# Two long attentions and the stage behind each: transposing and dividing the heads inside the attention

**Profile.** One profiled execution on the slowest core, in us unless ns is written; L12 is line 12 of the kernel. 1 busy time (PEld: TensorE's weight loads), 2 busy tenths in 40 slices (PEclk: granted clock), 3 DMA queues, 4 the chain that ended last, 5 costly groups with the idle time before them and its releaser, 6 DMA issues. The chain is left out here.

```text
span 1937.1 us, 58036 instructions
## 1 busy us (share of the span) xinstructions
PE 1713.7 (88%) x23064; PEld 1088.1 (56%) x23064; DVE 1419.4 (73%) x2880; ACT 1283.1 (66%) x2917; POOL 848.3 (44%) x1296
## 2 busy tenths in 40 slices
PE   3799999999999997599967899665999999999788
PEld 2266666666666664366644566442455555555546
DVE  5699999999999993477754776555788888887231
ACT  3288888888888885277742777422677777778230
POOL 2034443444434444455532555311376666766210
PEclk9599999999999998799988999886899999999875
DMA  3000000000000001311100111002000000000100
GB/s 116 27 15 22 20 15 15 15 15 16 24 16 15 15 3 43 112 25 24 28 12 3 25 27 28 15 1 113 24 19 28 28 28 18 26 28 3 38 0 22
DMA packets 30064, 51.46 MB, mean 27 GB/s; under 512 B 13184, under 2 KB 16754, under 8 KB 29316
## 3 DMA queue, kind: packets, MB, share of 16 engines
q1 hardware_dynamic: 29828, 48.16, 7.6%
HBM read 29.14 MB, written 9.44 MB: 20 GB/s over the span
## 5 line engine op out<-in xcount | busy, mean ns | idle before, releaser
L417 DVE TENSOR_REDUCE mix_part_max<-mix_ps_max 128x1 f32<-128x512 f32 (+3 forms) x1664 | 984.7, 652 | 147.5 <-PE mix_ps_max L304 94.1
L392 ACT ACTIVATE mix_probs<-mix_ps_exp 128x512 f32<-128x512 f32 (+3 forms) x1664 | 830.3, 580 | 173.4 <-PE mix_ps_exp L332 125.6
L304 PE MATMUL mix_ps_max<-mix_KS,mix_QS 72*32 72x512 bf16 (+2 forms) x6656 | 764.3, 380 | 36.4 <-DMA mix_KS<-k_parts 32.7
L332 PE MATMUL mix_ps_exp<-mix_QS,mix_KS 75*32 75x512 bf16 (+3 forms) x6656 | 741.2, 373 | 17.6 <-DMA mix_QS<-mix_m_rows 17.0
L359 PE MATMUL mix_ps_out<-mix_probs,mix_v_head 128*32 128x512 f32 (+3 forms) x3328 | 474.5, 572 | 1.2 <-ACT mix_probs L392 0.9
L304 PEld LDWEIGHTS mix_ps_max<-mix_KS,mix_QS 72*32 72x32 bf16 x6656 | 283.9, 97 | 266.9 <-DVE mix_part_max L417 117.5
L332 PEld LDWEIGHTS mix_ps_exp<-mix_QS,mix_KS 75*32 75x32 bf16 x6656 | 308.2, 98 | 168.4 <-issue 81.8
L235 POOL CAST mix_m_cols<-mix_neg_max 128x4 bf16<-128x4 f32 x128 | 23.8, 186 | 517.4 <-DVE mix_neg_max L423 516.2
L254 POOL TENSOR_TENSOR mix_halves<-mix_outs,mix_lower 64x512 f32<-64x512 f32 x128 | 163.3, 1275 | 10.2
L258 POOL TENSOR_TENSOR heads_out<-mix_halves,mix_lower 32x512 f32<-32x512 f32 x128 | 162.8, 1272 | 10.2
L359 PEld LDWEIGHTS mix_ps_out<-mix_probs,mix_v_head 128*32 128x32 f32 x3328 | 152.2, 111 | 21.7 <-issue 3.4
(11 more groups left out here) (195 smaller groups left out, 2178.6 us busy)
## 6 DMA issues: line engine op xcount, KB each, us to landing
mix_QS<-q_parts SPq DMA_DIRECT2D x96, 96.0 KB
mix_KS<-k_parts SPq DMA_DIRECT2D x96, 96.0 KB
local_v_shift<-local_v SPq DMA_DIRECT2D x62, 128.0 KB, 2.2
mix_QS<-mix_m_rows SPq DMA_DIRECT2D x384, 1.0 KB
q_parts<-proj_parts SPq DMA_DIRECT2D x6, 512.0 KB, 2.7
k_parts<-proj_parts SPq DMA_DIRECT2D x6, 512.0 KB, 3.3
wqkv<-in_wqkv SPq DMA_DIRECT2D x1, 1536.0 KB
xn_kept<-xn SPq DMA_DIRECT2D x1, 1024.0 KB, 4.8
```

The lines of the kernel that those rows point to most:

```text
L304: mm = nc.tensor.matmul(out[r, 0:n], QS[0:ROWS, s, i * P + r.start:i * P + r.stop], KS[0:ROWS, s, key0:key0 + n], start=True, stop=not masked)
L332: mm = nc.tensor.matmul(out[r, 0:n], KS[0:KROWS, s, kb * P + r.start:kb * P + r.stop], QS[0:KROWS, s, c * CH + first * P:(c + 1) * CH], st ...
L392: nc.scalar.activation(probs[:, b % PROB_SLOTS, j, first * P:CH], ps_exp[unit_at[u] % EXP_SLOTS][:, 0:(TPC - first) * P], ACT.Exp, scale=S ...
L417: nc.vector.tensor_reduce(part_max[:, g % 2, j, part:part + 1], ps_max[k % MAX_SLOTS][:, 0:n], AX.X, ALU.max).then_inc(max_taken, 1)
```

**Old kernel.**

| | us |
|---|---|
| median of 3 runs | 1944.31 |
| lowest, highest | 1938.84, 1944.33 |
| the profiled execution, its own time | 1938.88 |
| its span in the profile | 1937.1 |
| PE (TensorE) busy | 1713.7 (88%) |
| DVE (VectorE) busy | 1419.4 (73%) |
| ACT (ScalarE) busy | 1283.1 (66%) |
| POOL (GpSimd) busy | 848.3 (44%) |
| mean granted TensorE clock, of full speed | 0.928 |

**Reference program.**

```python
x = L0_attn_z
xn = _layernorm(x, axis=-1)
s = _L0_attn_ref(xn, ...)      # zn = layernorm(z) * scale + bias; softmax(q k / sqrt(8)) v
                               # then out @ w_proj + b_proj, and z is added
g = _silu(_L0_ffn_ref(xn, ...))  # two layers of local attention and feed-forward
x = x + s * g
xn = _layernorm(x, axis=-1)
s = _L1_attn_ref(xn, ...)      # causal attention, then out @ w_out.T
g = _silu(_L1_ffn_ref(xn, ...))  # shared expert + 2 of 8 routed experts
x = x + s * g
return x
```

**Modification.**

`attention` now transposes and divides each head itself: 24 units after a head's last unit, TensorE transposes it into one of the three banks of the max tiles and VectorE takes its reciprocal and product from there, in one sequence with the max tiles; the last head follows at the end. `heads_out` shrinks from 16 heads to three slots. From step 4 of an attention on, SyncE issues one table load of a later stage after each step's rows of maxima (20 tables in mix0, 18 in mix1; three large ones are halved). `gather_heads` goes. The normalised inputs stay in SBUF, so their store to DRAM in `project` and their load go too.

```diff
@@ -83,7 +83,10 @@
 STACKS = 3
 PV_LAG = 4
 OUT_SLOTS = 3
+HEAD_SLOTS = 3
 TURN_LAG = 16
+COLLECT_LAG = 24
+FIRST_TABLE = 4
 CHAIN = (0.26, 0.4)
 RAMP = 1.8
 
@@ -114,9 +117,7 @@
     return plan
 
 
-def attention(nc, mem, name, causal):
-
-
+def attention(nc, mem, name, causal, out_tok, tables):
 
@@ -124,6 +125,19 @@
     NU, NG, STEPS = len(units), len(units) // TPC, H * NC
     units_before = [sum(x[0] < g for x in units) for g in range(STEPS + 1)]
     tiles_before = [sum(x[0] < g for x in mtiles) for g in range(STEPS + 1)]
+
+    collect_at = {min(NU, units_before[(h + 1) * NC] + COLLECT_LAG): h for h in range(H - 1)}
+    collect_at[NU] = H - 1
+    tile_at, gather_at, items = [], {}, 0
+    for u in range(NU + 1):
+        if u in collect_at:
+            gather_at[collect_at[u]] = items
+            items += 1
+        if u < NU:
+            for k in plan[u]:
+                if k >= 0:
+                    tile_at.append(items)
+                    items += 1
 
     unit_at, turn_at, count = [], {}, 0
@@ -160,6 +174,8 @@
         halves = sb("halves", [P // 2, CH], F32)
         lower = sb("lower", [P // 2, CH], F32)
         none = sb("none", [P, VW], BF16)
+        heads_out = sb("heads_out", [P, HEAD_SLOTS, CH], F32)
+        inv = sb("inv", [P, TPC, NC], F32)
 
         ps_max = [ctx.enter_context(nc.psum_tensor(f"{name}_ps_max{s}", [P, CH], F32)) for s in range(MAX_SLOTS)]
         ps_exp = [ctx.enter_context(nc.psum_tensor(f"{name}_ps_exp{s}", [P, CH], F32)) for s in range(EXP_SLOTS)]
@@ -180,6 +196,8 @@
         out_taken = sem("out_taken")
         halved = sem("halved")
         out_folded = sem("out_folded")
+        inverted = sem("inverted")
+        tables_loaded = sem("tables_loaded")
 
         n_load = 2 * PARTS * 16
         n_m = PARTS * 16
@@ -214,6 +232,10 @@
                     if h >= 1:
                         sp.wait_ge(exp_scores, unit_at[units_before[h * NC] - 1] + 1)
                     load_rows(h + 2)
+                if FIRST_TABLE <= g < FIRST_TABLE + len(tables):
+                    dst, src = tables[g - FIRST_TABLE]
+                    sp.dma_start(dst, src).then_inc(tables_loaded, 16)
+            sp.wait_ge(tables_loaded, 16 * len(tables))
 
         @block.gpsimd
         def _(pool):
@@ -249,13 +271,15 @@
                 pool.wait_ge(v_staged, min(H, g // NC + 2))
                 if g:
                     pool.wait_ge(out_folded, g)
+                if h >= HEAD_SLOTS:
+                    pool.wait_ge(max_taken, gather_at[h - HEAD_SLOTS] + 1)
                 nc.gpsimd.tensor_copy(lower[0:64, :], outs[64:128, g % OUT_SLOTS, :]).then_inc(halved, 1)
                 pool.wait_ge(halved, 3 * g + 1)
                 nc.gpsimd.tensor_tensor(halves[:, :], outs[0:64, g % OUT_SLOTS, :], lower[:, :], ALU.add).then_inc(halved, 1)
                 pool.wait_ge(halved, 3 * g + 2)
                 nc.gpsimd.tensor_copy(lower[0:VW, :], halves[VW:2 * VW, :]).then_inc(halved, 1)
                 pool.wait_ge(halved, 3 * g + 3)
-                nc.gpsimd.tensor_tensor(mem.heads_out[VW * c:VW * (c + 1), h * CH:(h + 1) * CH],
+                nc.gpsimd.tensor_tensor(heads_out[VW * c:VW * (c + 1), h % HEAD_SLOTS, :],
                                         halves[0:VW, :], lower[0:VW, :], ALU.add).then_inc(out_folded, 1)
 
             nc.gpsimd.memset(none[:], 0.0).then_inc(v_cleared, 1)
@@ -290,15 +314,26 @@
         def _(pe):
             quarters = [slice(r, r + VW) for r in range(0, P, VW)]
 
+            def max_bank(at):
+                if at >= MAX_SLOTS:
+                    pe.wait_ge(max_taken, at - MAX_SLOTS + 1)
+                return ps_max[at % MAX_SLOTS]
+
+            def gather(h):
+                out = max_bank(gather_at[h])
+                pe.wait_ge(out_folded, (h + 1) * NC)
+                for j in range(TPC):
+                    mm = nc.tensor.transpose(out[:, j * P:(j + 1) * P], heads_out[:, h % HEAD_SLOTS, j * P:(j + 1) * P],
+                                             mem.ident[:, :])
+                mm.then_inc(max_scores, 1)
+
             def max_tile(k):
                 g, j, part, key0, n = mtiles[k]
                 h, c = divmod(g, NC)
                 s, i = h % STACKS, c * TPC + j
                 if k == tiles_before[h * NC]:
                     pe.wait_ge(loads[s], n_load * (h // STACKS + 1))
-                if k >= MAX_SLOTS:
-                    pe.wait_ge(max_taken, k - MAX_SLOTS + 1)
-                out = ps_max[k % MAX_SLOTS]
+                out = max_bank(tile_at[k])
                 masked = causal and key0 + n == (i + 1) * P
                 for r in quarters:
                     mm = nc.tensor.matmul(out[r, 0:n], QS[0:ROWS, s, i * P + r.start:i * P + r.stop],
@@ -363,6 +398,8 @@
 
             pe.wait_ge(v_cleared, 3)
             for u in range(NU):
+                if u in collect_at:
+                    gather(collect_at[u])
                 for k in plan[u]:
                     if k >= 0:
                         max_tile(k)
@@ -373,6 +410,7 @@
                 exp_unit(u)
                 for b in groups_after(u):
                     pv(b)
+            gather(H - 1)
 
         @block.scalar
         def _(act):
@@ -410,18 +448,39 @@
 
         @block.vector
         def _(dve):
-            for k, (g, j, part, _, n) in enumerate(mtiles):
-                dve.wait_ge(max_scores, k + 1)
+            def max_tile(k):
+                g, j, part, _, n = mtiles[k]
+                dve.wait_ge(max_scores, tile_at[k] + 1)
                 if k == tiles_before[g] and g >= 2:
                     dve.wait_ge(max_folded, g - 1)
-                nc.vector.tensor_reduce(part_max[:, g % 2, j, part:part + 1], ps_max[k % MAX_SLOTS][:, 0:n], AX.X,
-                                        ALU.max).then_inc(max_taken, 1)
+                nc.vector.tensor_reduce(part_max[:, g % 2, j, part:part + 1],
+                                        ps_max[tile_at[k] % MAX_SLOTS][:, 0:n], AX.X, ALU.max).then_inc(max_taken, 1)
                 if k + 1 == tiles_before[g + 1]:
-                    dve.wait_ge(max_taken, k + 1)
+                    dve.wait_ge(max_taken, tile_at[k] + 1)
                     if g >= 2:
                         dve.wait_ge(m_split, 4 * (g - 1))
                     nc.vector.tensor_reduce(neg_max[:, g % 2, :], part_max[:, g % 2, :, 0:part + 1], AX.X, ALU.max,
                                             negate=True).then_inc(max_folded, 1)
+
+            def gather(h):
+                turned = ps_max[gather_at[h] % MAX_SLOTS][:, :].rearrange("p (j c r) -> p j c r", c=NC, r=VW)
+                dve.wait_ge(max_scores, gather_at[h] + 1)
+                if gather_at[h]:
+                    dve.wait_ge(max_taken, gather_at[h])
+                nc.vector.reciprocal(inv[:, :, :], turned[:, :, :, HD]).then_inc(inverted, 1)
+                dve.wait_ge(inverted, h + 1)
+                nc.vector.tensor_tensor(
+                    out_tok[:, :, h * HD:(h + 1) * HD].rearrange("p (c j) d -> p j c d", c=NC),
+                    turned[:, :, :, 0:HD], inv[:, :, :].unsqueeze(3).broadcast_to([P, TPC, NC, HD]),
+                    ALU.mult).then_inc(max_taken, 1)
+
+            for u in range(NU + 1):
+                if u in collect_at:
+                    gather(collect_at[u])
+                if u < NU:
+                    for k in plan[u]:
+                        if k >= 0:
+                            max_tile(k)
 
 
 class Norm:
@@ -487,7 +546,7 @@
             norm.gpsimd(pool)
 
 
-def project(nc, mem, name, src, xn, wide, wq, wk, wv, keep, affine=None):
+def project(nc, mem, name, src, xn, wide, wq, wk, wv, affine=None):
 
 
 
@@ -505,21 +564,16 @@
         third_part = sem("third_part")
         v_ready = sem("v_ready")
         parts_stored = sem("parts_stored")
-        kept = sem("kept")
         norm = Norm(nc, mem, sem, src, xn)
         block = ctx.enter_context(nc.Block())
 
         @block.sync
         def _(sp):
-            if keep[1] is wide:
-                sp.wait_ge(wide_ready, NC)
-            sp.dma_start(keep[0], keep[1][:]).then_inc(kept, 16)
             for n, dram in enumerate((mem.q_parts_dram, mem.k_parts_dram)):
                 for g, part_ready in enumerate((first_part, second_part, third_part)):
                     sp.wait_ge(part_ready, NC * (n + 1))
                     sp.dma_start(dram[g], parts[n][:, g, :]).then_inc(parts_stored, 16)
             sp.wait_ge(parts_stored, 2 * PARTS * 16)
-            sp.wait_ge(kept, 16)
 
         @block.gpsimd
         def _(pool):
@@ -589,60 +643,6 @@
                     dve.wait_ge(second_part, n * NC + c + 1)
                     nc.vector.tensor_tensor(parts[n][:, 2, col], rest[:, col], parts[n][:, 1, col],
                                             ALU.subtract).then_inc(third_part, 1)
-
-
-def gather_heads(nc, mem, name, out_tok, loads, later_loads=(), later=None):
-
-
...
@@ -1321,11 +1321,6 @@
         biased = sem("biased")
```

(85 more changed lines are left out.)

**Predicted.** The prediction took TensorE as the limit in the two long attentions. It set 27 us saved behind them against 14 us of transposes coming back inside, 13 us saved, giving 1931 us, between 1922 and 1941.

**Outcome.** The kernel now needs 0.7% more time.

| | us |
|---|---|
| before, median | 1941.33 |
| after, median (lowest, highest) | 1955.29 (1953.20, 1958.91) |
| ratio, 95% interval | 1.007, 1.0055 to 1.0085 |
| span of the profiled execution, before and after | 1937.1, 1952.0 |

The account below looks back on a forecast made before the run.

Parts of the forecast that it names:

- the two ends: Stage between each attention and its projection: 17.3 us in mix0 and 9.7 in mix1 leave the path, 27 together.
- The way that it named to a slower time: Table loads sharing SyncE's queue with maxima rows: 38 tables holding TensorE 1 us each give about 1969 us; slower 0.07.
- The term: Transposes of 15 heads inside each attention, up to 0.56 us each: 17 us together, taken as about 14.

**Why the prediction was wrong.**

**The main cause.** The changed kernel took 1955.29 us against 1941.33 because TensorE, in order, had to stand at each head's transposes in the dense attention (mix0) until GpSimd had folded that head's last step, that is, added up its four partial sums into `heads_out`. TensorE stood 1.28 us a head, 18.3 us for the 14 heads between 70 and 760 us, and VectorE behind it 1.81 us a head. The transposes stood 24 units behind their head's last unit; a unit is 128 keys by 512 queries of scores, 64 of them a head in mix0, 0.66 us each. With the transposes 32 units behind a head instead of 24, and nothing else altered, the kernel took 1931.99 us and a head of mix0 42.80 us instead of 44.03. With GpSimd told to fold the last step of a head before it splits the next step's row maxima, at the lag of 24, a head of mix0 took 42.71 us as well, though in the causal attention (mix1) that order cost more than it won in mix0 and the kernel took 1960.39 us. Two ways of having the fold done in time give mix0 the same head, so this is shown.

**What was right.** The prediction took 27 us off the two ends, as the stage between attention and projection goes and only the last head remains; from the last fold to the projection, 27.8 were measured. It gave the table loads (weights and tables of later stages) in the queue of the maxima's rows no time in its sum: with tables and kept inputs moved alone, heads took 42.10 us in mix0 and 27.36 in mix1, as before, and the kernel 1927.43 us. The way that it named to a slower time, tables that hold TensorE up, did not happen; the time came out slower by another.

**The step that failed.** The prediction charged each head inside the attention with the length of its transposes alone, at most 0.56 us, shaded to 14 us for the 30 heads. Measured: 1.9 us in mix0 and 0.78 in mix1, 41 us in all. The term was sized as work on an engine; of the 27 us that it lacked, about 19 (15 heads at 1.28 us) were a dependency. The profile before showed it already. GpSimd's row of the split (L235) has 517.4 us of idle time, nearly all ended by VectorE's maxima, and the code folds one step only after the next split. Before, at the end of a head of mix0, ScalarE's save of the sums and the end of GpSimd's fold of them were these:

```profile
381.98 0.60 ACT L400 ACTIVATE mix_outs<-mix_ps_out 128x512 f32<-128x512 f32 x1
...
394.93 1.27 POOL L258 TENSOR_TENSOR heads_out<-mix_halves,mix_lower 32x512 f32<-32x512 f32 x1
```

By the code, ScalarE saves a step's sums about four units into the next step. From there to the end of the fold it was 14.2 us before (381.98 to 396.20), and after too (397.6 to 411.8). That is 21 units of 0.66 us, so the fold is done some 25 units behind the head, and TensorE asks after 24. That sum was not made; the new reader of `heads_out` inside the loop was taken to find its data ready.

The Trainium skill, in "TensorE: Matmul & The Clock Gate" (Part 2, Step-by-step), says that matmuls stay in program order and only weight loads are pulled ahead. For the matmuls this trace agrees: from 410.66, when the previous ones end, to 411.94 none ran, though by the code the max tiles and units behind the transposes need no fold.

**The rest of the term.** Without the wait, a head inside still cost 42.80 - 42.1 = 0.7 us in mix0 and 28.20 - 27.35 = 0.85 in mix1, in the kernel with the lag of 32: some 23 us for 30 heads, not 14. TensorE's own part of it reads 0.56 us (411.94 to 412.50), just the upper bound that the prediction then shaded down; what makes up the rest was not taken apart. Nor did the prediction set the heads' own share of the two ends against their cost inside. With the tables alone moved it is 11.4 us from the end of the last fold to the projection in mix0 and 12.2 in mix1, 23.6 together; with the heads inside 5.3 of these remain. So moving the heads inside two nearly full engines saves 18.3 us and costs 23.2 even where nothing waits, 4.9 lost. Another 3.3 us go to the projections, whose first 16 transposes took 3.65 and 3.56 us with the lag of 32 and 1.94 in each with the tables alone. That makes 8.2 of the 8.5 us between these two profiled spans (1932.8 and 1924.3); the medians are 4.6 us apart (1931.99 and 1927.43).

**What is left over.** 41 us lost and 27.8 saved leave 2 of the 14.9 us between the spans of before and after. The changed kernel was 3.7 us behind when GpSimd copied the values of the third head of mix0 (147.28 against 143.59), and its first transposes inside come only after that, at 147.4. 1.4 us of these it had lost when GpSimd copied the values of the first head (50.33 against 48.95); between 80 and 100 us TensorE was granted 0.58 of its clock after and 0.74 before. The kernel with the lag of 32 had 0.59 there, the one with the last fold first, which runs the same work in the same order up to there, 0.70, so it is not put down to the change. Some 2 us were won in other places, which were not taken apart.

**What to carry to other kernels.**

Before work moves into a loop whose engines run in order, find when its input is ready there, not only how long it takes: follow the producer in its own engine's order, with what that engine waits for first, and give the consumer a lag beyond that. A lag that is short by 1.3 us on a full engine costs every pass, and here one constant turned a loss of 0.7% into a gain of 0.4%. And part a change before judging it: the loads alone, which fill an idle queue, were worth more (1927.43 us) than loads and transposes together even with the longer lag (1931.99), since the transposes left an empty stage for a full engine.

**What the hardware showed unexpectedly.**

The stage that only transposes also raised TensorE's clock for the next one. With `gather_heads` kept, the granted clock was 0.63 in the mean over its first 5 us and 1.00 after that, 2.4 GHz, and the projection's 16 transposes took 1.94 us. Without it, TensorE came to the projection from an idle stretch of 4.81 us, four transposes and another 1.48 us idle, ran at 0.50, 1.2 GHz, and the same 16 transposes took 3.65 us. The rise did not outlast a longer wait: in the kernel before, the clock behind mix0 was 1.00 between 771 and 776 us too, but then TensorE stood idle for 10.32 us, the projection ran at 0.50 and its 16 transposes took 3.65 us. Window, length, busy us of PE, PEld, DVE, ACT and POOL, clock, DMA; the kernel with tables alone, and then the changed kernel:

```profile
767.00:772.00 5.00, 4.88 (x29) 4.91 (x30) 2.19 (x11) 0.00 (x0) 0.00 (x0) 0.63 0.01 2
772.00:777.00 5.00, 4.01 (x37) 3.78 (x35) 4.31 (x22) 0.00 (x0) 0.00 (x0) 1.00 0.00 0
777.00:779.40 2.40, 2.04 (x19) 2.07 (x20) 0.00 (x0) 1.37 (x3) 2.05 (x2) 1.00 0.00 0
```

```profile
800.50:804.50 4.00, 3.67 (x18) 3.70 (x19) 0.00 (x0) 1.79 (x3) 3.69 (x3) 0.50 0.00 0
```
